# Delta-rule layer: output projection of a chunk placed two chunks later, copy of the last level on ScalarE, masks of the first heads one group sooner

### Which function is being tuned?

```python
def step(S_state, inp):                       # one token, 16 heads, state 64 x 64
    q_t, k_t, v_t, g_t, beta_t = inp
    S_state = S_state * jnp.exp(g_t)[..., None, None]
    kv = jnp.einsum('bhkv,bhk->bhv', S_state, k_t)
    delta = (v_t - kv) * beta_t[..., None]
    S_state = S_state + k_t[..., None] * delta[..., None, :]
    o_t = jnp.einsum('bhkv,bhk->bhv', S_state, q_t)
    return (S_state, o_t)
_, o = jax.lax.scan(step, S0, (qT, kT, vT, gT, bT))
of = jnp.transpose(o, (1, 0, 2, 3)).astype(jnp.float32)
of = of * jax.lax.rsqrt(jnp.mean(of * of, axis=-1, keepdims=True) + EPS)
o = of * (1.0 + norm_weight) * jax.nn.silu(z)
out = o.reshape(b, s, V_DIM) @ W_out.T        # 1024 -> 512: "the output projection"
...
x = _layernorm(x + out)
```

### Which lines change?

The output projection leaves piece 9. For chunks 0 and 1 it becomes four quarters (`project(t - 2, g)`, two of the eight blocks of the inner sum each), issued on TensorE after each of the four groups of the preparation of chunk t = 2 and 3, into bank 5. ScalarE copies the sum to SBUF (`projected`), VectorE adds it to the residual and takes the statistics in level 1 (`residual`), and normalizes in level 2 (`normed`). The projection of chunk 2 is issued between the last level of chunk 3 and the tail, that of chunk 3 after piece 8 of the tail. The copy of `V` in the last level moves from VectorE to ScalarE. The masks `W` of the heads of groups 0 and 1 are made after group 2, those of groups 2 and 3 after group 3; before, all were made after group 3.

```diff
--- before.py
+++ after.py
@@ -1192,14 +1192,17 @@
                             for c in range(4):
                                 mm = T.transpose(o[:, c * P:(c + 1) * P], vt[:, (4 * r + c) * P:(4 * r + c + 1) * P], m.ident[:])
                             B.filled(("oT", t, r), mm)
-                    elif piece == 9:
-                        if t == 0:
-                            pe.wait_ge(sem("g_o_in"), 16)
+
+                def project(t, g):
+                    if t == 0 and g == 0:
+                        pe.wait_ge(sem("g_o_in"), 16)
+                    if g == 0:
                         for r in range(2):
                             B.emptied(pe, ("oT", t, r))
-                        o = B.fill(pe, ("out", t), 6)
-                        for k in range(VD_T):
-                            mm = T.matmul(o[:], oT[:, k, :], w_o[:, k, :], start=(k == 0), stop=(k == VD_T - 1))
+                        B.fill(pe, ("out", t), 5)
+                    for k in (2 * g, 2 * g + 1):
+                        mm = T.matmul(m.bank[5][:], oT[:, k, :], w_o[:, k, :], start=(k == 0), stop=(k == VD_T - 1))
+                    if g == NG1 - 1:
                         B.filled(("out", t), mm)
 
                 def blk(n):
@@ -1233,6 +1236,8 @@
                             for n, c in enumerate((QKT // 2 + g, g)):
                                 mm = T.matmul(o[:, n * P:(n + 1) * P], xc[r, QKT // 2 + g, ts], xc[r, c, ts], start=True, stop=True)
                             B.filled(("kq", t, g, a), mm)
+                        if t >= 2:
+                            project(t - 2, g)
                     pe.wait_ge(sem("g_X1T"), 2 * t + 2)
                     o = [B.fill(pe, ("X", t, q, 0), 4 + q) for q in range(2)]
                     ends = both(*[(o[q], lambda r, n, i, q=q: W[q][r, i, :], lambda r, n, i: m.ident[r, r]) for q in range(2)])
@@ -1282,10 +1287,13 @@
                         for i in range(8):
                             mm = T.matmul(o[LO, i * 64:(i + 1) * 64], Y[q][HI, i, :], xt[HI, 8 * q + i, HI], start=True, stop=True)
                         B.filled(("XO", t, q), mm)
-                    if t:
-                        state(t - 1, 2 * TOP + 1)
+                for g in range(NG1):
+                    project(NT - 2, g)
                 for piece in range(PIECES):
                     state(NT - 1, piece)
+                    if piece == 8:
+                        for g in range(NG1):
+                            project(NT - 1, g)
 
             @block.sync
             def _(sp):
@@ -1367,9 +1375,13 @@
                         for r in range(2):
                             B.empties(("oT", t, r), nc.scalar.copy(oT[:, 4 * r:4 * r + 4, :],
                                                                    B.read(act, ("oT", t, r))[:].rearrange("p (k t) -> p k t", k=4)))
-                    elif piece == 10:
-                        act.wait_ge(sem("g_mv"), t + 1)
-                        rstd_act(nc, act, chain, rs[:, t:t + 1], mv[:, t, 1:2], m.eps_ln[:], 1.0, sem("g_rs"))
+
+                def projected(t):
+                    B.empties(("out", t), nc.scalar.copy(kt, B.read(act, ("out", t))[:]))
+
+                def spread(t):
+                    act.wait_ge(sem("g_mv"), t + 1)
+                    rstd_act(nc, act, chain, rs[:, t:t + 1], mv[:, t, 1:2], m.eps_ln[:], 1.0, sem("g_rs"))
 
                 for t in range(NT):
                     for g in range(NG1):
@@ -1381,6 +1393,8 @@
                             h = GH * g + i
                             ins = A(D[g % 2][:, i, :], o[:, i * P:(i + 1) * P], ACT.Exp, bias=ng[:, t, h:h + 1])
                         B.empties(("d", t, g), ins)
+                    if t >= 2:
+                        projected(t - 2)
                     for q in range(2):
                         evacuate(("X", t, q, 0), X[q])
                     for lv in range(1, TOP + 1):
@@ -1404,19 +1418,26 @@
                                 B.empties(("XT", t, q, lv), ins)
                         if t:
                             state(t - 1, 2 * lv - 1)
+                        if t >= 2 and lv == 1:
+                            spread(t - 2)
                         if before:
                             before.act(act, DELTA_LEVEL[t][lv - 1][1])
-                    if t:
-                        state(t - 1, 2 * TOP)
+                    for q in range(2):
+                        o = B.read(act, ("V", t, q))[HI, :].rearrange("p (h l) -> p h l", h=8)
+                        B.empties(("V", t, q), nc.scalar.copy(Y[q][HI], o))
                     if before:
                         before.act(act, DELTA_LAST[t])
                     for q in range(2):
                         o = B.read(act, ("XO", t, q))[LO, :].rearrange("p (h l) -> p h l", h=8)
                         B.empties(("XO", t, q), nc.scalar.copy(XT[t % 2][LO, 8 * q:8 * q + 8, HI], o))
-                    if t:
-                        state(t - 1, 2 * TOP + 1)
+                projected(NT - 2)
                 for piece in range(PIECES):
                     state(NT - 1, piece)
+                    if piece == 0:
+                        spread(NT - 2)
+                    if piece == 8:
+                        projected(NT - 1)
+                spread(NT - 1)
 
             @block.vector
             def _(dve):
@@ -1504,13 +1525,14 @@
                         chain.step(V.tensor_tensor(heads(vt[:], NV), heads(vt[:], NV), bcast(ms[:], DV), ALU.mult))
                         dve.wait_ge(sem("g_zn"), t + 1)
                         V.tensor_tensor(vt[:], vt[:], zs[:, t, :], ALU.mult).then_inc(sem("g_og"), 1)
-                    elif piece == 9:
-                        o = B.read(dve, ("out", t))
-                        B.empties(("out", t), V.tensor_tensor(m.x[:, t, :], m.x[:, t, :], o[:], ALU.add))
-                        B.emptied(dve, ("out", t))
-                        layer_norm_stats(nc, dve, chain, sem, "g", t, m.x[:, t, :], stat[:], mv[:, t, :])
-                    elif piece == 11:
-                        norm_tail(nc, dve, sem("g_rs"), chain, sem, "g", m.x, t, m.x[:, t, :], mv[:, t, :], rs[:, t:t + 1])
+
+                def residual(t):
+                    B.emptied(dve, ("out", t))
+                    chain.step(V.tensor_tensor(m.x[:, t, :], m.x[:, t, :], kt, ALU.add))
+                    layer_norm_stats(nc, dve, chain, sem, "g", t, m.x[:, t, :], stat[:], mv[:, t, :])
+
+                def normed(t):
+                    norm_tail(nc, dve, sem("g_rs"), chain, sem, "g", m.x, t, m.x[:, t, :], mv[:, t, :], rs[:, t:t + 1])
 
                 for i in range(2):
                     B.read(dve, ("z", 2 * NT - 1))
@@ -1535,11 +1557,12 @@
                             B.empties(("kq", t, g, a), V.tensor_tensor(PT[t % 2][:, GH * g + 2 * a:GH * g + 2 * a + 2, :],
                                                                        D[g % 2][:, 2 * a:2 * a + 2, :],
                                                                        over(o[a][:, P:2 * P], 2), ALU.mult))
-                    for q in range(2):
-                        dve.wait_ge(sem("g_MTI"), NG1 * t + 2 * q + 2)
-                        for r in (LO, HI):
-                            ins = V.tensor_tensor(W[q][r], MT[r, 8 * q:8 * q + 8, r], over(m.level0T[r, :], 8), ALU.mult)
-                        ins.then_inc(sem("g_X1T"), 1)
+                        if g >= 2:
+                            q = g - 2
+                            dve.wait_ge(sem("g_MTI"), NG1 * t + 2 * q + 2)
+                            for r in (LO, HI):
+                                ins = V.tensor_tensor(W[q][r], MT[r, 8 * q:8 * q + 8, r], over(m.level0T[r, :], 8), ALU.mult)
+                            ins.then_inc(sem("g_X1T"), 1)
                     for lv in range(1, TOP + 1):
                         for q in range(2):
                             o = B.read(dve, ("Y", t, q, lv))[:].rearrange("p (h l) -> p h l", h=8)
@@ -1548,26 +1571,25 @@
                             B.empties(("Y", t, q, lv), V.tensor_tensor(Y[q], o, over(m.level[:, lv - 1, :], 8), ALU.mult))
                         if t:
                             state(t - 1, 2 * (lv - 1))
+                        if t >= 2 and lv == 1:
+                            residual(t - 2)
+                        if t >= 2 and lv == 2:
+                            normed(t - 2)
                         if before:
                             before.dve(dve, DELTA_LEVEL[t][lv - 1][0])
                         if t:
                             state(t - 1, 2 * lv - 1)
                         if before:
                             before.dve(dve, DELTA_LEVEL[t][lv - 1][1])
-                    for q in range(2):
-                        if q == 0:
-                            B.read(dve, ("XT", t, 1, TOP))
-                            B.read(dve, ("X", t, 1, TOP))
-                        o = B.read(dve, ("V", t, q))[HI, :].rearrange("p (h l) -> p h l", h=8)
```

(10 more changed lines are left out.)

### What did one profiled run look like?

The page is one execution under the profiler, slowest core; times in us unless marked ns, Lnnn a source line. Parts: engine busy times, 40 slices in busy tenths (PEclk is TensorE's granted clock), DMA queues, the critical chain, the costliest instruction groups (busy, mean ns, idle before and its releaser), DMA issues. The chain is left out here.

```text
span 4548.3 us, 84159 instructions
## 1 busy us (share of the span) xinstructions
PE 3624.1 (80%) x33302; PEld 2469.8 (54%) x33462; DVE 2824.8 (62%) x7601; ACT 1433.2 (32%) x3869; POOL 1511.0 (33%) x1460
## 2 busy tenths in 40 slices
PE   6779888888777788797777878887778777887776
PEld 3444477784443377794443367786444356777111
DVE  4653434266876756566778656656778665657565
ACT  3432332224422332233431332222541332222222
POOL 1111201013454422232436332221346242221776
PEclk9889898798888897798889978878889887879555
DMA  3111000133345322244347312243445432244887
GB/s 138 50 68 56 19 2 2 70 142 124 113 149 184 123 73 77 94 153 162 112 127 241 130 43 78 88 151 132 149 120 181 161 95 63 72 156 154 284 286 264
DMA packets 105891, 556.01 MB, mean 122 GB/s; under 512 B 19600, under 2 KB 19984, under 8 KB 97936
## 3 DMA queue, kind: packets, MB, share of 16 engines
q0 software_dynamic: 81920, 402.72, 28.0%
q1 hardware_dynamic: 20976, 143.08, 8.3%
q10 hardware_dynamic: 2592, 4.72, 0.3%
HBM read 541.54 MB, written 8.91 MB: 121 GB/s over the span
## 5 line engine op out<-in xcount | busy, mean ns | idle before, releaser
L1978 POOL DMA_INDIRECT ring<-experts_dram,idx x1024 | 1053.8, 1029 | 1710.8 <-DVE xr L2042 1347.1
L2042 DVE SCALAR_TENSOR_TENSOR xr<-ring,sum_w,xr 128x512 f32<-128x512 f32 x778 | 596.6, 767 | 105.2 <-ACT sum_w L2005 98.3
L2015 DVE CUSTOM_DVE_ANT_0 ring<-ring,ht 128x256 f32<-128x256 f32 x1024 | 480.1, 469 | 204.5 <-DMA ring<-experts_dram,idx 181.5
L686 ACT ACTIVATE s_pre<-bank,s_ncs 128x128 f32<-128x128 f32 x1024 | 286.7, 374 | 315.6 <-PE bank L521 172.4
L2112 PE MATMUL bank<-ring,xT 128*128 128x512 f32 x246 | 242.9, 1092 | 115.7 <-ACT xT L2125 115.5
L1210 PE MATMUL bank<-g_work 64*64 64x64 f32 x9728 | 315.9, 219 | 15.7 <-DVE g_work L1548 15.7
L1210 PEld LDWEIGHTS bank<-g_work 64*64 64x64 f32 x9728 | 304.9, 134 | 26.2 <-DVE g_work L1548 21.5
L1349 ACT COPY g_work<-bank 128x512 f32<-128x512 f32 x288 | 154.6, 589 | 489.0 <-PE bank L1210 489.0
L765 DVE TENSOR_TENSOR s_cv<-s_pre,s_g 128x512 f32<-128x512 f32 x256 | 219.6, 881 | 139.3 <-ACT s_pre L686 139.1
L1548 DVE TENSOR_TENSOR g_work<-bank,level 128x512 f32<-128x512 f32 x160 | 103.0, 686 | 248.0 <-PE bank L1210 248.0
L532 PE MATMUL bank<-s_cv,s_xd 128*32 128x128 f32 x2048 | 121.0, 315 | 128.7 <-DVE s_cv L765 128.5
(11 more groups left out here) (339 smaller groups left out, 7081.6 us busy)
## 6 DMA issues: line engine op xcount, KB each, us to landing
ring<-experts_dram,idx POOLq DMA_INDIRECT x1024, 4.5
slotA<-w_xbc_dram SPq DMA_DIRECT2D x5, 2560.0 KB, 8.8
slotB<-w_z_dram SPq DMA_DIRECT2D x5, 2048.0 KB, 13.3
slotC<-w_o_dram SPq DMA_DIRECT2D x5, 2048.0 KB, 17.7
slotA<-w_qkv_dram SPq DMA_DIRECT2D x4, 2048.0 KB, 9.0
slotB<-w_qkv_dram SPq DMA_DIRECT2D x4, 2048.0 KB, 15.1
slotC<-w_z_dram SPq DMA_DIRECT2D x4, 2048.0 KB, 8.6
slotA<-w_o_dram SPq DMA_DIRECT2D x4, 2048.0 KB, 9.0
```

The source lines that it names most:

```text
L686: ins = A(lb[:, n % 2, i, :], bank[n % 2][:, i * P:(i + 1) * P], ACT.Exp, bias=ncs[:, t, h:h + 1])
L1978: self.nc.gpsimd.indirect_dma_start(out=self.s.rows[:, n % EBUF, i, :], out_offset=None, in_=self.d["experts"], in_offset=bass.IndirectOff ...
L2015: self.nc.vector.tensor_tensor_reduce(out=down, in0=down, in1=self.m.ht[:, t, :], scale=1.0, scalar=0.0, op0=ALU.mult, op1=ALU.add, accum_ ...
L2042: self.nc.vector.scalar_tensor_tensor(x, self.s.rows[:, n % EBUF, i, DP:], self.s.w[:, n % EBUF, i:i + 1], x, ALU.mult, ALU.add).then_inc( ...
```

### What were the times without the change?

| | |
|---|---|
| time, median of 3 runs | 4563.18 us (4555.59 to 4565.05) |
| the profiled execution: its time, its span | 4550.02 us, 4548.3 us |
| TensorE busy (matmul) | 3624.1 us, 80% |
| VectorE busy | 2824.8 us, 62% |
| ScalarE busy | 1433.2 us, 32% |
| GpSimd busy | 1511.0 us, 33% |
| granted TensorE clock, mean over the span | 0.841 of full speed |

### Did it help?

New time over old: 0.9754, so faster.

The kernel takes 4448.25 us (median of 4 runs, 4443.2 to 4455.08) against 4559.39 us (4 runs, 4553.07 to 4565.05): 111 us less, ratio 0.9754 with a 95% interval of 0.9733 to 0.9775. The prediction was 4476 us.

A forecast was written before the change was run, and what follows sets the result against it. The prediction took TensorE's chain to bound the delta rule, with everything between levels paid in full. Gains of 98, 19 and 14 us less 28 and 16 made 87 us, so 4476 us, range 4415 to 4548.

The forecast's parts named there:

- the moved projection: Ahead of the last level of chunks 1 to 3: taking out the projection saves 7.13 us, 12 times in four batches.
- the early masks: In preparations: half of 3.43 us of masks moves ahead of the last group, 0.9 us saved 16 times, 14 us.
- the copy of V: Ahead of XO: about 2 of 3.29 us idle saved, about 1 us returns; XO saves up to 1.6 us, 12 times.
- its place in the queue: After the levels: TensorE idles 3.29 us because VectorE's copy of V queues behind the residual sum.
- The sum for the levels: Levels of chunks 1 to 3: projection and V wait out, ScalarE waits back; 8 us, 12 times, 98 us.
- the quarters of the projection pay with the clock: In 8 preparations: dense quarters hold the clock up for most of it, so they cost 2 us each, 16 us.
- 28 us more in the tails: Ahead of each tail: the projection of chunk 2 now stands there, costing 7 us, 4 times.

### Why the time and its direction came out as forecast, and where the sum was wrong

The kernel became 111 us faster (4559.4 to 4448.3); the forecast was 87 us, with the moved projection as its main term: 42 us net, 56 with the early masks, against 31 us for the copy of V. The larger cause is the copy: TensorE's idle time of 3.29 us in nine chunks ahead of XO (the 32 matmuls that read the copy), spent waiting for VectorE to make it, and the low clock that this idle time leaves behind it. With the copy alone moved to ScalarE, and the projection where it was, the kernel took 4477.2 us, 82 us less. With the projection moved and the masks early, but the copy still on VectorE, it took 4495.8 us, 64 us less. So the copy is worth 82 us alone and 47.5 on top of the projection's move and the early masks; these are worth 64 us alone and 29 on top of the copy.

- **The copy of V was to be worth 2 us of wait and 1.6 us of XO in each of 12 chunks, less 1 us of new waits for ScalarE: 31 us. This is the step that failed.** The wait shrank from 30.9 to 6.1 us in all, 2.1 us a chunk, so that part held on the average, and the 6.1 us, 0.64 to 0.70 us in nine chunks, are all that shows of new waits. XO gave 9.1 of the 19 us booked: only seven of the twelve had taken 3.67 us, and six still take 2.60 to 3.05 us after. What the sum left out is that the wait costs more than its length and more than a slow XO. With three matmul pairs whose results nobody reads issued into this wait, and no wait taken away, the kernel took 4513.6 us, 48 us less (interval 35 to 60): XO (3.67 to 2.07 us each) fell by 13 us in all, and behind it the preparations by 14, the levels by 11 and the tails by 10. So about 48 of the 82 us are the clock, and the 31 us of waiting are most of the rest. The forecast booked the clock for XO alone, and took the clock of the preparations for a matter of the quarters.
- **That VectorE's copy was late because of its place in the queue held; that the residual sum was what stood ahead of it did so only in part.** In the kernel before, the residual sum starts when the projection is done, two expert steps follow it, and the copy comes behind them, though V is there at 2770.3 us (times in us from the start of the span):

```profile
2768.30 0.69 DVE L1509 TENSOR_TENSOR x<-x,bank 128x512 f32<-128x512 f32 x1 [7.40 <-PE bank L1202]
2772.04 0.74 DVE L2042 SCALAR_TENSOR_TENSOR xr<-ring,sum_w,xr 128x512 f32<-128x512 f32 x1
2772.81 1.30 DVE L1562 COPY g_work<-bank 64x512 f32<-64x512 f32 x2
```

  Left on VectorE but ahead of the residual sum and these expert steps, the copy gave 4495.9 us, 66 of the 82 us, with no wait left at XO. With the projection moved and the copy back on VectorE behind the levels, the residual sum was gone from the queue, yet the expert steps still stood ahead of the copy, and TensorE waited 30.4 us at nine places, as before.
- **7.13 us of projection leaving each of 12 level chains was booked as the largest gain, with 44 us given back. Out of the levels they did go, but what the move is worth depends on the copy.** Beside the copy, the projection's move and the early masks are worth 29 us (4477.2 to 4448.3): the levels of chunks 1 to 3 fell from 729.8 to 640.8 us, but their preparations rose from 209.1 to 236.4 us and the tails from 177.3 to 212.3, so that 62 of the 89 us come back. Without the copy they are worth 64 us (4559.3 to 4495.8), near the 56 booked. Why the two parts do not add is not shown: by stages of the profiled executions the shortfall is spread over the levels and the tails (9 us each), XO and the preparations (4 us each) and the stretch behind the delta rule (9 us), which neither part touches.
- **The sum for the levels was too small.** It booked 98 us: 86 for the projection and 24 for the wait, less 12 for new waits. Measured, with the wait ahead of XO, are 123.7 us: 86 for the projection, 24.6 for the wait with the new one already taken off, and 13.5 us more, for which the sum had no term. In chunk 2 of the second batch these are 3.8 us, with the granted clock of its levels 1.00 instead of 0.92. That XO gave 10 us less than booked hides part of this, and chunk 0 grew by 1.3 us where its masks were to save 4; that the sum's misses partly offset each other is luck.
- **2 us more in each of 8 preparations of chunks 2 and 3, since the quarters of the projection pay with the clock: the size about held, the need for quarters did not.** These eight grew by 11.3 us in all, where 16 were booked, less 7 for their early masks; in the second batch their granted clock was 0.85 and 0.80, instead of 0.50 in both. With 7/8 of the projections of chunks 0 and 1 left out, the kernel took 4453.2 us, no less: preparations at 0.50 and 0.58, and levels that begin at the low clock. With the projection issued whole behind the fourth group it took 4442.5 us, the same: the groups run at the low clock there, but the levels start at full clock.
- **28 us more in the tails, since the projection of chunk 2 now stands ahead of each**: measured are 26.1 us. In the last batch this projection takes 9.69 us, the first 5.1 us of them at a granted clock of 0.50, where 7 us were booked:

```profile
3914.30 9.69 PE L1204 MATMUL bank<-slotA,xT 128*128 128x512 f32 x16
```

- **0.9 us from making half of the masks earlier, 16 times**: the first preparation of a batch, which nothing else of the change touches, is 20.30 us before and 19.70 after, so 0.6 us, about 10 us if it is the same in all 16. The masks were not run alone.

The clock has two levels here: XO's 32 matmuls take 3.67 us at one and 2.08 us at the other, with a granted clock of 0.50 in the preparation of the kernel before and of 1.00 in the levels of the changed one, which are 1.2 and 2.4 GHz. The Trainium skill, "TensorE: Matmul & The Clock Gate", Part 1, says that "the default state is throttled, and activity releases the throttle"; the run with filled waits agrees, 48 us less for work without a use.

What stays open: about 10 us of the difference between the two profiled executions lie behind the last delta rule (484.1 and 474.5 us, other runs 474.3 to 478.5), where nothing was changed; the share of the 82 us that is neither wait nor clock, since the kernel with filled waits scatters by 20 us; and why the clock falls sooner behind the copy that stays on VectorE ahead of the residual sum, where the profiled run took 4513.8 us and the fastest 4478.7.

### What carries over to other kernels?

A short wait of TensorE on a dense chain is to be priced at its length plus the low clock behind it, through the next stages as well: read the duration of one and the same matmul group on both sides of the wait. Here 31 us of waiting cost some 48 us more in clock, and moving a copy up in a queue brought as much (66 us) as moving a projection off the chain (64 us with the early masks). Moving work off a chain gains only what its new place hides: read the clock of the new place and look for a wait there. Do not add the gains of two parts that were each measured alone: 82 and 64 us made 111.

### What was not expected of the hardware?

Work without a use made the kernel faster: three matmul pairs, 2.84 us each time, in nine waits brought 48 us. In the same manner, leaving out 7/8 of eight projections (7/8 of 57 us at full clock) made the kernel no faster: the preparations of chunks 2 and 3 fell from a granted clock of 0.85 and 0.80 to 0.58 and 0.50 in the second batch, and the levels began at the low clock. And a preparation does not shrink in step with the clock: it takes 20.8 us at a granted clock of 0.50 and still 17.1 us at 0.73, with the copy of V alone moved, because VectorE, busy 16.46 of those 17.1 us, becomes what TensorE waits for:

```profile
2755.10:2772.20 17.10, 9.35 (x66) 7.55 (x68) 16.46 (x49) 5.92 (x20) 9.15 (x8) 0.73 0.30 93
```
